# Experts of a small transformer: one activation, and GpSimd makes the rounded half

## The edit

ScalarE evaluates the activation once for each bank, into hf, which gets a second slot. GpSimd copies hf into the rounded half hh, with a counter of its own (hh_in), and VectorE subtracts as before, released by that copy. GpSimd also waits for outputs(e-2) before it overwrites a slot of hh, which ScalarE did before. The input of a unit is split by GpSimd in the middle of the unit before it, with a copy in place of the multiplication by ones, and GpSimd's loop over the rounds is written out.

```diff
-        hf = sb("moe_hidden", [P, FC, S], c)
+        hf = sb("moe_hidden", [P, 2, FC, S], c)
...
                 def hidden(e):
-                    _, q, full, _ = ye_c.next()
-                    wait(act, full, q)
                     for f in range(FC):
                         bank, q, full, free = hid_c.next()
                         act.wait_ge(full, q + 1)
-                        wait(act, hl_in, E * FC * i + FC * (e - 1) + f + 1)
-                        nc.scalar.activation(hf[:, f, :], bank[:, :], ACT.Gelu_apprx_tanh, bias=b1[:, e, f:f + 1])
-                        nc.scalar.activation(hh[:, e % 2, f, :], bank[:, :], ACT.Gelu_apprx_tanh,
+                        wait(act, hl_in, E * FC * i + FC * (e - 2) + f + 1)
+                        nc.scalar.activation(hf[:, e % 2, f, :], bank[:, :], ACT.Gelu_apprx_tanh,
                                              bias=b1[:, e, f:f + 1]).then_inc(free, 1)
...
                 def low(e):
                     for f in range(FC):
-                        _, q, _, free = hid_c.next()
-                        dve.wait_ge(free, q + 1)
-                        nc.vector.tensor_tensor(hl[:, e % 2, f, :], hf[:, f, :], hh[:, e % 2, f, :].bitcast(F32),
+                        dve.wait_ge(hh_in, E * FC * i + FC * e + f + 1)
+                        nc.vector.tensor_tensor(hl[:, e % 2, f, :], hf[:, e % 2, f, :], hh[:, e % 2, f, :].bitcast(F32),
                                                 ALU.subtract).then_inc(hl_in, 1)
...
-            def unit(r, b):
-                i = r * B + b
-                if not (isinstance(r, int) and r == 0):
-                    pool.wait_ge(y_done, i - B + 1)
-                wait(pool, gate.full[0], (2 + E) * (i - 1) + 1)
+            hid_c = hid.cursor()
+
+            def halves(b, i):
+                wait(pool, y_done, i - B + 1)
+                wait(pool, hid.full[3], E * (i - 1))
                 y = yT[:, b, 1:S + 1]
-                nc.gpsimd.tensor_tensor(yh[:, b % 2, :], y, ones[:, 0:1].broadcast_to([P, S]), ALU.mult).then_inc(y_in, 1)
+                nc.gpsimd.tensor_copy(yh[:, b % 2, :], y).then_inc(y_in, 1)
                 pool.wait_ge(y_in, 2 * i + 1)
                 nc.gpsimd.tensor_tensor(yl[:, b % 2, :], y, yh[:, b % 2, :].bitcast(F32), ALU.subtract).then_inc(y_in, 1)
 
-            for b in range(B):
-                unit(0, b)
-            with pool.Fori(1, R) as r:
+            def high(i, e):
+                for f in range(FC):
+                    _, q, _, free = hid_c.next()
+                    pool.wait_ge(free, q + 1)
+                    if e < 2:
+                        wait(pool, ye.full[e], 2 * i)
+                    else:
+                        pool.wait_ge(ye.full[e % 2], 2 * i + 1)
+                    nc.gpsimd.tensor_copy(hh[:, e % 2, f, :], hf[:, e % 2, f, :]).then_inc(hh_in, 1)
+
+            def body(r, more):
+                hid_c.begin(r)
                 for b in range(B):
-                    unit(r, b)
+                    i = r * B + b
+                    high(i, 0)
+                    high(i, 1)
+                    if b < B - 1 or more:
+                        halves((b + 1) % B, i + 1)
+                    high(i, 2)
+                    high(i, 3)
+                hid_c.end()
+
+            halves(0, 0)
+            for r in range(R):
+                body(r, r < R - 1)
```

More of the change, by code:

```diff
@@ L181, in experts @@
         y_in, hl_in = sem("moe_y_in", c), sem("moe_hl_in", c)
+        hh_in = sem("moe_hh_in", c)
         z_done, th_done, cw_done = sem("z_done", c), sem("th_done", c), sem("cw_done", c)
@@ L271, in _ @@
         def _(act):
-            gate_c, hid_c, ye_c = gate.cursor(), hid.cursor(), ye.cursor()
+            gate_c, hid_c = gate.cursor(), hid.cursor()
             def unit(r, b):
@@ L310, in body @@
             def body(r):
-                for cur in (gate_c, hid_c, ye_c):
+                for cur in (gate_c, hid_c):
                     cur.begin(r)
@@ L329, in _ @@
             chain = Chain(dve, self_v, LINKS, LINKS)
-            gate_c, hid_c, ye_c, dl_c = gate.cursor(), hid.cursor(), ye.cursor(), dl.cursor()
+            gate_c, ye_c, dl_c = gate.cursor(), ye.cursor(), dl.cursor()
             def unit(r, b):
@@ L397, in body @@
                 chain.begin(r)
-                for cur in (gate_c, hid_c, ye_c, dl_c):
+                for cur in (gate_c, ye_c, dl_c):
                     cur.begin(r)
```

## The program it belongs to

```python
for r in range(R):                                   # R = 4
    flat = cur.reshape(-1, h)                        # 2048 x 128
    logits = flat @ Wg[r] + bg[r]
    vals, idx = jax.lax.top_k(logits, TOPK)          # 2 of E = 4
    w = jax.nn.softmax(vals, axis=-1)
    cw = jnp.sum(jax.nn.one_hot(idx, E, dtype=flat.dtype) * w[..., None], axis=1)
    hmid = jax.nn.gelu(jnp.einsum('nh,ehf->enf', flat, W1) + b1[:, None, :])   # f = 512
    y = jnp.einsum('enf,efh->enh', hmid, W2) + b2[:, None, :]
    out = jnp.einsum('ne,enh->nh', cw, y)
    cur = cur + out.reshape(b, s, h)
```

## Where the time went without the edit

| what | value |
|---|---|
| time, three runs | 3788.05 us median (3776.86 to 3795.83) |
| span of the profiled execution, its own time | 3772.0 us |
| busy over the span: TensorE, VectorE, ScalarE, GpSimd | 93%, 64%, 58%, 41% |
| experts' units, first and 16th gate matmul begin near | 3288 and 3731 us |
| 3500 to 3550 us: TensorE, VectorE, ScalarE, GpSimd busy | 47.84, 34.68, 39.05, 2.64 us |
| the same stretch, granted clock of TensorE | 1.00 |
| GpSimd copy of 128 x 128 float32 (line 1778, C_xs), mean | 0.294 us |
| one unit: gate, first hidden matmul, transposes, outputs(0) begin | 3495.70, 3496.51, 3504.11, 3504.47 us |

### Its profile

One profiled execution on the slowest core, in us unless ns is written; L12 is line 12 of the kernel. 1 busy time (PEld: TensorE's weight loads), 2 busy tenths in 40 slices (PEclk: granted clock), 3 DMA queues, 4 the chain that ended last, 5 costly groups with the idle time before them and its releaser, 6 DMA issues. The chain is left out here.

```text
span 3772.0 us, 71455 instructions
## 1 busy us (share of the span) xinstructions
PE 3516.9 (93%) x23687; PEld 2353.7 (62%) x23687; DVE 2421.7 (64%) x4609; ACT 2174.1 (58%) x5796; POOL 1562.7 (41%) x1286
## 2 busy tenths in 40 slices
PE   7969999999999999999999999999999979899998
PEld 4746666666666666666666666666666648666666
DVE  4557667656676666676666766666666535476776
ACT  2436556566565565565655655566656524377776
POOL 2436445444454454454544544455544415200010
PEclk9989999999999999999999999999999989799999
DMA  0010000000000000000000000000000010000000
GB/s 26 0 50 1 2 2 1 24 7 2 2 1 24 7 2 2 1 24 7 2 2 2 23 7 2 2 2 7 7 2 2 1 36 1 1 1 1 0 0 11
DMA packets 20691, 27.78 MB, mean 7 GB/s; under 512 B 4909, under 2 KB 16995, under 8 KB 19555
## 3 DMA queue, kind: packets, MB, share of 16 engines
q1 hardware_dynamic: 20323, 22.86, 2.0%
HBM read 21.81 MB, written 1.05 MB: 6 GB/s over the span
## 5 line engine op out<-in xcount | busy, mean ns | idle before, releaser
L1177 POOL TENSOR_TENSOR loc_qk<-loc_qk,loc_t 128x512 f32<-128x512 f32 x384 | 491.9, 1281 | 1052.1 <-DVE loc_ss L1002 1024.1
L632 PE MATMUL bank<-loc_wqkv,loc_xs 128*128 (+1 forms) x1152 | 635.5, 649 | 30.0 <-POOL loc_xs L1162 14.6
L892 ACT ACTIVATE loc_ex<-loc_sm,loc_mx 128x160 f32<-128x160 f32 (+1 forms) x1536 | 624.2, 413 | 0.9 <-DVE loc_mx L1055 0.8
L670 PE MATMUL bank<-loc_pT,loc_V 128*64 128x128 f32 x3072 | 580.9, 297 | 2.7 <-ACT loc_pTb L868 2.7
L998 DVE TENSOR_TENSOR loc_qk<-bank,loc_tab 128x512 f32<-128x512 f32 x384 | 259.1, 675 | 448.9 <-ACT loc_sq L843 441.9
L1184 POOL TENSOR_TENSOR loc_qk<-loc_qk,loc_rn 128x512 f32<-128x512 f32 x384 | 398.4, 1068 | 224.3 <-DVE loc_rn L151 224.3
L1202 POOL TENSOR_TENSOR loc_ex<-loc_ex,loc_rr 128x1024 f32<-128x1024 f32 (+1 forms) x192 | 425.6, 2217 | 116.4 <-DVE loc_rr L1032 92.7
L876 ACT ACTIVATE loc_OT<-bank 128x512 f32<-128x512 f32 x192 | 114.2, 595 | 548.7 <-PE bank L673 507.9
L670 PEld LDWEIGHTS bank<-loc_pT,loc_V 128*64 128x64 f32 x3072 | 289.0, 137 | 139.8 <-issue 75.6
L843 ACT ACTIVATE loc_sq<-bank 128x512 f32<-128x512 f32 x384 | 226.8, 597 | 235.4 <-PE bank L632 215.8
L673 PE MATMUL bank<-loc_pTb,loc_V 32*64 32x32 f32 x2304 | 343.8, 229 | 0.0
(11 more groups left out here) (238 smaller groups left out, 6382.6 us busy)
## 6 DMA issues: line engine op xcount, KB each, us to landing
loc_wqkv<-L_ffn_Wqkv SPq DMA_DIRECT2D x6, 1536.0 KB, 6.6
loc_wo<-L_ffn_Wo SPq DMA_DIRECT2D x6, 512.0 KB, 4.0
loc_w<-L_ffn_W SPq DMA_DIRECT2D x6, 341.0 KB
moe_w<-L_ffn_W SPq DMA_DIRECT2D x1, 1024.0 KB
out<-otok SPq DMA_DIRECT2D x4, 256.0 KB, 2.5
cst<-shape_tables SPq DMA_DIRECT2D x1, 827.0 KB, 4.6
loc_w<-L_ffn_W SPq DMA_DIRECT2D x6, 128.0 KB
C_wq<-L_xattn_W_q SPq DMA_DIRECT2D x1, 512.0 KB, 3.5
```

What stands on the lines that cost most here:

```text
L632: nc.tensor.matmul(bank[:, :], xs[:, j % 2, :], rhs, start=True, stop=True).then_inc(full, 1)
L670: last = nc.tensor.matmul(bank[lo:hi, i * P:(i + 1) * P], V[:, jk, h, :], pT[:, 2 * r + e, i, :], start=True, stop=(jk == 0))
L892: last = nc.scalar.activation(ex[:, jt % 2, i, 0:w], sm[:, i, 0:w], ACT.Exp, bias=mx[:, i:i + 1], accum_out=rs[:, i:i + 1])
L1177: chain.link(g.tensor_tensor(x, x, t2[:, s, :, :], ALU.add))
```

## Measured

New time over old: 1.0071, so slower.

The changed kernel takes 3810.35 us (median of 6 runs, 3801.8 to 3827.98), the kernel before 3788.89 us (6 runs): a ratio of 1.0071, with a 95% interval of 1.0047 to 1.0095.

What follows compares the result with a forecast made beforehand. TensorE, busy about 48 of every 50 us in the experts' stretch, was taken to wait on VectorE before the transposes. Sixteen units each growing by 3.5 us add 56 us, for a forecast of 3842 us, range 3778 to 3900.

Steps and rivals of the forecast that it cites:

- the remainders and copies get in each other's way, and the transposes begin later, not sooner: In each expert unit, VectorE's remainders and GpSimd's copies exclude each other and take turns, delaying the transposes; 2 to 5 us.
- the copies break up the gate's chain: On VectorE ahead of the transposes, GpSimd's copies interrupt the gate's chain, so the transposes start later; no separate size given.
- about 30 us, more than the unit has: VectorE and GpSimd per unit of about 29.5 us: 16 x (0.69 + 0.8) is 24 us, plus halves, sums and gate's chain.
- 2 to 5 us a unit: Expected growth of each of the 16 expert units, say 3.5 us, or 56 us in all.
- the 32 us that the forecast held possible: Most that could be won in the experts' stretch: transposes start at 7.6 us where matmuls need 5.5, some 2 us a unit.

## Looking back

### Why the prediction was right, and where its sum was off

**The main cause.** GpSimd's copies hold up VectorE's operations that read two tensors from SBUF, and a small one that reads a single tensor, and they do so exactly on the path to the transposes of the gate's weights, for which TensorE stands still. From the first hidden matmul of a unit: the gate's chain was done at 4.56 us (before: 4.83), then the first expert's four remainders took 3.31 us (2.50), then the two small operations that finish the weights 0.57 and 0.53 us (0.17 and 0.18), and the transposes began at 8.91 us (7.60). That is -0.27 + 0.81 + 0.75 = 1.29 of the 1.31 us by which they came later. Holding the second expert's copies back until the gate's weights are done brought the transposes to 7.3 us and took the whole loss away (3794.17 us against 3795.14 for the kernel before, run beside it), though it makes the copied halves later. Adding copies that nobody waits for to the kernel before brought the transposes to 9.6 to 9.8 us and made the stretch from the first unit's gate to the 16th's 53.1 us longer. A longer chain of steps is not the cause: with a fill of zeros in place of each copy, the same step in the same place and nothing read (the rounded halves are then left out of the computation), the kernel was 0.3% faster than before.

**The sum.** The profiled execution of the changed kernel is 44.1 us longer. Of these, 11.2 lie ahead of the experts, where the code is the same. From the first unit's gate to the 16th's it lost 30.9 us: 19.8 in the waits for the transposes over 15 units, and 11.1 behind the transposes, from the seven units where TensorE's clock fell to 1.2 GHz. The last unit's wait makes the other 2.0. The waits alone are 21.8 us, and the medians differ by 21.5 us. How often the clock falls in a typical execution is not known from one profile; in the profiled one its fall is about a third of the 30.9 us.

**Right: the remainders and copies get in each other's way, and the transposes begin later, not sooner.** The forecast read this from a subtraction of 64 columns that took 1.04 us beside GpSimd's work where its like took 0.23. After the change a multiplication and an addition of that size, in the same chain, take 0.65 us. The Trainium skill, "SBUF — State Buffer", section "Who interferes with whom", states that a VectorE instruction with two SBUF inputs contends with a GpSimd instruction that reads SBUF and not with one that only writes it. The runs agree: these two took 0.65 us beside a copy and 0.23 beside a fill. One reason in the forecast, that the copies break up the gate's chain, was only half of it. With the rounded halves made by ScalarE again and the input's split still moved, the chain was done at 3.41 us, so the copies put some 1.1 us on it; but the change also took the split off this chain, which the forecast left out, and the chain ended 0.27 us sooner than before. The delay came behind it.

**Wrong step: "about 30 us, more than the unit has".** The forecast added copies and remainders up as a full resource, 16 x (0.69 + 0.8), and expected 2 to 5 us a unit, 3.5 at the likeliest, or 56 us in all (added to 3788 that is 3844; it wrote 3842). The pair was mis-sized: a copy alone takes 0.61 us, not 0.8 (beside VectorE's work it took 0.80 on the mean, waiting included), and where copies and remainders met back to back they alternated, one of each about every 1.0 us and not 1.49 (four remainders in 4.12 us, in the kernel that holds the second expert's copies back), or 16 us a unit (an estimate). And only the collisions ahead of the transposes matter. Behind them a unit took 21.1 us before and 21.1 after wherever the clock held, although the remainders there were stretched as well. So the unit grew by 1.3 us, at the undisturbed clock, which is below the 2 to 5 that were forecast. That the measured 3810 lies within the forecast's 3778 to 3900 says little of the size: the range also holds the time of the kernel before, and the loss forecast at the likeliest was two and a half times the measured one. The fall of the clock, which adds to the profiled loss, was not in the forecast at all.

**Where the gain of the single activation went.** It is real: the last matmul of the first two hidden layers starts 5.34 us after the first one and no longer 6.4. But TensorE then stands before the transposes, whose weights VectorE issues behind the first expert's remainders. With half of the hidden layers' activations gone and that order kept, the saved microsecond became waiting: over the 16 units TensorE stood 47.6 us ahead of the transposes in place of 9.9. Even with fills in place of the copies the stretch from the first unit's gate to the 16th's was only 14.8 us shorter than before, less than half of the 32 us that the forecast held possible, because the gate's chain and four undisturbed remainders alone take until about 6.5 us.

### What to carry to other kernels

Before work moves to GpSimd, list the VectorE operations with two SBUF inputs that will run beside it, and ask which of them something waits for: here equally long remainders (a mean of 904 and of 908 ns) cost nothing in one order, and 30.9 us of the experts' units in the other, a part of it through the clock. A wait that keeps a helper's copies away from the short chain others stand on can be worth more than starting them early. And an engine that is relieved gains only as far as the next thing that its consumers wait for.

### What the runs showed of the hardware

- A 128 x 512 copy from float32 to the rounded type took GpSimd 0.61 us alone; the multiplication by a broadcast one, which it replaces, took 1.04 us in the first unit of the kernel before, where VectorE's operation began after it and waited, and 1.55 to 1.58 in the others, where it began beside a VectorE operation with two SBUF inputs.
- VectorE's TENSOR_SCALAR of 16 columns, with one SBUF input, was stretched too. The one that marks the chosen experts took 0.17 us with GpSimd idle, 0.35 to 0.37 beside a copy and 0.32 to 0.43 beside a fill; the one that finishes the weights 0.17, 0.53 and 0.21 to 0.27. So unlike the operations with two SBUF inputs it is not spared by a GpSimd operation that only writes. The Trainium skill, "SBUF — State Buffer", section "Who interferes with whom", states that tensor_scalar can enter a mode that takes both shared ports. The stretching agrees with that; no run here shows the mode itself. TENSOR_REDUCE beside a copy stayed at 0.22 us.
- TensorE's clock fell from 2.4 to 1.2 GHz behind the transposes only in the two kernels whose wait left the engine idle for about 3 us there (3.17 in the changed kernel, 2.97 in the one with copies that nobody waits for: mean clock 0.97 and 0.94 from the second unit to the 16th). Even there it fell in 7 and in 10 of the units and not in all, though the idle stretch was nearly the same in each. In the other kernels, with idle stretches of 1.59 us and less ahead of the transposes, it stayed at 1.00 over these units. At the lower clock matmuls of 512 columns started 0.42 us apart in place of 0.23.
